# A kernel of twelve decoder sublayers: in the last feed forward stage, every second step takes its downward product in plain floats

## The edit

With `half_weights`, every step with an even number no longer rounds and splits `hid`: its downward product is one plain float product, with a copy of the downward weights that ScalarE widens from bf16 once for each pair. Odd steps stay as they were. `hid` gets 8 places.

```diff
@@ -901,7 +901,10 @@
         cslot = [st.sb(f"c{i}", [P, N]) for i in range(SLOTS)]
         gate = st.sb("gate", [P, 2, S])
         prod = st.sb("prod", [P, 2 * S])
-        hid = st.sb("hid", [P, 4, S])
+        HELD = 8 if half_weights else 4
+        hid = st.sb("hid", [P, HELD, S])
+        w_down = [st.sb(f"w_down{i}", [P, P]) for i in range(SLOTS)] if half_weights else None
+        w_whole = [st.sem(f"w_whole{i}") for i in range(SLOTS)] if half_weights else None
         hid_hi, hid_lo = st.sb("hid_hi", [P, RING, S], F32R), st.sb("hid_lo", [P, RING, S], F32R)
         outT = st.sb("outT", [P, N])
         rt = Lent(outT, cslot[2], cslot[3])
@@ -939,6 +942,14 @@
 
             return h // B // SLOTS, h // B % SLOTS, h % B
 
+        def whole(h):
+
+            return half_weights and h % 2 == 0
+
+        def rounded_until(h):
+
+            return (h + 1) // 2 if half_weights else h + 1
+
         def split_at(h):
 
             if h == DLAG + 2:
@@ -984,6 +995,8 @@
                 for turn in range(TURNS - 1):
                     for s in range(SLOTS):
                         sp.wait_ge(w_low[s], turn + 1)
+                        if half_weights:
+                            sp.wait_ge(w_whole[s], turn + 1)
                         fetch(s, turn + 1)
                         sp.wait_ge(down_done, PRE + turn * SLOTS * B + (s + 1) * B)
                         fetch_cw(s, turn + 1)
@@ -1013,7 +1026,7 @@
 
                     e, blk = divmod(g, B)
                     pe.wait_ge(hidden, g + 1)
-                    nc.tensor.matmul(acc[blk][:, :], shared[:, e, 2 * P:3 * P], hid[:, g % 4, :], start=(e == 0), stop=False)\
+                    nc.tensor.matmul(acc[blk][:, :], shared[:, e, 2 * P:3 * P], hid[:, g % HELD, :], start=(e == 0), stop=False)\
                         .then_inc(down_done, 1)
 
                 def up(h):
@@ -1032,11 +1045,17 @@
 
                 def down(h):
 
-                    _, s, blk = place(h)
+                    turn, s, blk = place(h)
                     w = (w_hi[s], None if half_weights else w_lo[s])
-                    pe.wait_ge(hid_high, h + 1)
-                    out = product(acc[blk][:, :], w, slice(2 * P, 3 * P), hid_hi[:, h % RING, :], hid_lo[:, h % RING, :], False,
-                                  h >= STEPS - B, h + 1)
+                    if whole(h):
+                        if blk == 0:
+                            pe.wait_ge(w_whole[s], turn + 1)
+                        pe.wait_ge(hidden, PRE + h + 1)
+                        out = nc.tensor.matmul(acc[blk][:, :], w_down[s][:, :], hid[:, h % HELD, :], start=False, stop=h >= STEPS - B)
+                    else:
+                        pe.wait_ge(hid_high, rounded_until(h))
+                        out = product(acc[blk][:, :], w, slice(2 * P, 3 * P), hid_hi[:, h % RING, :], hid_lo[:, h % RING, :], False,
+                                      h >= STEPS - B, rounded_until(h))
                     out.then_inc(closed if h >= STEPS - B else down_done, 1)
 
                 def turn_back(c):
@@ -1102,12 +1121,19 @@
                         act.wait_ge(hidden, g - 1)
                     nc.scalar.activation(gate[:, g % 2, :], gbank[g % AHEAD][:, :], ACT.Silu).then_inc(gated, 1)
 
+                def widen_down(s, turn):
+
+                    act.wait_ge(arrived[s], 16 * turn + 16)
+                    nc.scalar.activation(w_down[s][:, :], wslot[s][:, 2 * P:3 * P], ACT.Copy).then_inc(w_whole[s], 1)
+
                 def round_hidden(h):
 
+                    if whole(h):
+                        return
                     act.wait_ge(hidden, PRE + h + 1)
                     if h >= RING:
                         act.wait_ge(down_done, PRE + h - RING + 1)
-                    nc.scalar.activation(hid_hi[:, h % RING, :], hid[:, h % 4, :], ACT.Copy).then_inc(hid_high, 1)
+                    nc.scalar.activation(hid_hi[:, h % RING, :], hid[:, h % HELD, :], ACT.Copy).then_inc(hid_high, 1)
 
                 def take(c):
 
@@ -1133,6 +1159,8 @@
                     shared_gate(g)
                     if 1 <= g < SLOTS - 1 and not half_weights:
                         split_weights(g, 0)
+                    if g < SLOTS - 1 and half_weights:
+                        widen_down(g, 0)
                 for c in range(B):
                     act.wait_ge(cw_turned, c + 1)
                     nc.scalar.activation(cwT[:, c * S:(c + 1) * S], turn_banks[c][0:E, :], ACT.Copy).then_inc(cw_taken, 1)
@@ -1143,9 +1171,12 @@
                     nc.scalar.activation(gate[:, h % 2, :], gbank[h % 2][:, :], ACT.Silu).then_inc(gated, 1)
                     if h:
                         round_hidden(h - 1)
-                    if split_at(h) and not half_weights:
+                    if split_at(h):
                         act.wait_ge(down_done, PRE + h - DLAG - 1)
-                        split_weights(*split_at(h))
+                        if half_weights:
+                            widen_down(*split_at(h))
+                        else:
+                            split_weights(*split_at(h))
                 if followed:
                     roots_next(nc, T)
                 take(0)
@@ -1171,11 +1202,12 @@
                 for s in range(SLOTS - 1):
                     split_weights(s, 0)
                 for h in range(STEPS):
-                    pool.wait_ge(hid_high, h + 1)
-                    if h >= RING:
-                        pool.wait_ge(down_done, PRE + h - RING + 1)
-                    nc.gpsimd.tensor_tensor(hid_lo[:, h % RING, :], hid[:, h % 4, :], hid_hi[:, h % RING, :], ALU.subtract)\
-                        .then_inc(hid_low, 1)
+                    if not whole(h):
+                        pool.wait_ge(hid_high, rounded_until(h))
+                        if h >= RING:
+                            pool.wait_ge(down_done, PRE + h - RING + 1)
+                        nc.gpsimd.tensor_tensor(hid_lo[:, h % RING, :], hid[:, h % HELD, :], hid_hi[:, h % RING, :], ALU.subtract)\
+                            .then_inc(hid_low, 1)
                     if split_at(h):
                         if half_weights:
                             pool.wait_ge(down_done, PRE + h - DLAG - 1)
@@ -1193,9 +1225,9 @@
                         return
                     made.append(g)
                     dve.wait_ge(gated, g + 1)
-                    if g >= 4:
-                        dve.wait_ge(down_done, g - 3)
-                    nc.vector.tensor_tensor(hid[:, g % 4, :], ubank[g % AHEAD][:, :], gate[:, g % 2, :], ALU.mult).then_inc(hidden, 1)
+                    if g >= HELD:
+                        dve.wait_ge(down_done, g - HELD + 1)
+                    nc.vector.tensor_tensor(hid[:, g % HELD, :], ubank[g % AHEAD][:, :], gate[:, g % 2, :], ALU.mult).then_inc(hidden, 1)
                 dve.wait_ge(loaded, 16 * len(loads))
                 dve.wait_ge(scored, 1)
                 route(nc, T, rt, dve, link, score, cw, shared_product)
@@ -1218,11 +1250,13 @@
                     p = prod[:, h % 2 * S:(h % 2 + 1) * S]
                     nc.vector.tensor_tensor(p, ubank[h % 2][:, :], gate[:, h % 2, :], ALU.mult).then_inc(multiplied, 1)
                     dve.wait_ge(multiplied, h + 1)
-                    if h >= 4:
-                        dve.wait_ge(hid_low, h - 3)
+                    if h >= HELD and whole(h):
+                        dve.wait_ge(down_done, PRE + h - HELD + 1)
+                    elif h >= HELD:
+                        dve.wait_ge(hid_low, rounded_until(h - HELD))
                     elif h == 0:
                         dve.wait_ge(down_done, PRE)
-                    nc.vector.tensor_tensor(hid[:, h % 4, :], p, cslot[s][:, blk * S:(blk + 1) * S], ALU.mult).then_inc(hidden, 1)
+                    nc.vector.tensor_tensor(hid[:, h % HELD, :], p, cslot[s][:, blk * S:(blk + 1) * S], ALU.mult).then_inc(hidden, 1)
                 for c in range(B):
                     dve.wait_ge(turned_back, c + 1)
                     x = T.X[:, c * TPB:(c + 1) * TPB, :]
```

## What the kernel has to compute

```python
def _L3_ffn_ref(x, gate_w, bias, W1, W3, W2, sw1, sw3, sw2):
    X = x.reshape(-1, D)
    scores = jax.nn.sigmoid((X @ gate_w.T).astype(jnp.float32))
    _, idx = jax.lax.top_k(scores + bias[None, :], K)
    w = jnp.take_along_axis(scores, idx, axis=-1)
    w = w / jnp.clip(jnp.sum(w, axis=-1, keepdims=True), 1e-12, None)
    ...
    h = jax.nn.silu(jnp.einsum('ecd,edi->eci', xe, W1)) * jnp.einsum('ecd,edi->eci', xe, W3)
    ye = jnp.einsum('eci,eid->ecd', h, W2)
    ...
    out = yrows.reshape(-1, K, D).sum(axis=1)
    out = out + jax.nn.silu(X @ sw1.T) * (X @ sw3.T) @ sw2.T
    return out.reshape(x.shape)
```

## Where the time went without the edit

| what | value |
|---|---|
| median of 3 executions | 2444.63 us (2435.88 to 2444.80) |
| the profiled execution, its span | 2446.44 us, 2444.7 us |
| PE, DVE, ACT, POOL busy over the span | 88%, 71%, 50%, 48% |
| 2358 to 2387 us (steps of the last stage), 29.00 us long: POOL busy | 29.00 us |
| the same stretch: DVE, PE, ACT busy | 28.46, 26.26, 17.86 us |
| the same stretch: granted TensorE clock, busy share of DMA engines | 1.00, 0.71 |
| 2330 to 2437 us, mean of one: `hid_lo` on POOL, `hid` on DVE, `prod` on DVE | 1622, 1170, 678 ns |
| the same: `hid_hi` and Silu on ACT, `w_hi` on POOL | 632, 581, 968 ns |

### Its profile

How to read it: one execution, slowest core, us unless ns; L and a number is a source line. 1 busy time by engine, 2 the same in 40 slices (tenths; PEclk the granted TensorE clock), 3 DMA queues, 4 the chain that set the end, 5 groups by cost and what they waited for, 6 DMA issues and landing times. The chain is left out here.

```text
span 2444.7 us, 37814 instructions
## 1 busy us (share of the span) xinstructions
PE 2141.9 (88%) x12822; PEld 1482.2 (61%) x12822; DVE 1735.3 (71%) x3653; ACT 1214.2 (50%) x2508; POOL 1174.9 (48%) x1354
## 2 busy tenths in 40 slices
PE   6998779578999976658999999999999977869888
PEld 3666557455788854455666666666666645548655
DVE  5778678655788865665777777778766764479498
ACT  6888545223566652234444444544444433444455
POOL 5332028001699940117766776667665610004298
PEclk8999889867999988768999999999999998989899
DMA  1000015000766600012442434333433331000184
GB/s 49 2 3 2 7 48 123 7 6 21 172 154 153 155 21 20 1 68 39 89 102 74 105 72 106 76 102 82 93 91 73 83 78 41 0 1 1 41 180 108
DMA packets 64904, 161.92 MB, mean 66 GB/s; under 512 B 7995, under 2 KB 19003, under 8 KB 57416
## 3 DMA queue, kind: packets, MB, share of 16 engines
q1 hardware_dynamic: 64712, 159.50, 27.7%
HBM read 156.46 MB, written 3.01 MB: 65 GB/s over the span
## 5 line engine op out<-in xcount | busy, mean ns | idle before, releaser
L2361 PE MATMUL bank<-l2h_og,l2h_wo 128*128 128x512 f32 x512 | 260.2, 593 | 1.6 <-DVE LNT L2622 1.6
L2471 ACT ACTIVATE l2h_pr<-twin,l2h_nmx 128x512 f32<-128x512 f32 x256 | 176.0, 688 | 152.1 <-PE bank L2350 105.4
L2463 ACT ACTIVATE l2h_prT<-bank 128x512 f32<-128x512 f32 x256 | 151.6, 592 | 195.0 <-PE bank L2350 195.0
L1177 POOL TENSOR_TENSOR l1m_hid_lo<-l1m_hid,l1m_hid_hi 128x512 fp32r<-128x512 f32 x128 | 209.5, 1657 | 46.4 <-ACT l1m_hid_hi L1110 46.1
L2625 DVE TENSOR_REDUCE l2h_nmx<-twin 128x2 f32<-128x1024 f32 x128 | 156.0, 1219 | 93.3 <-PE twin L2339 93.2
L2700 POOL TENSOR_TENSOR l2h_vs<-l2h_vg 128x256 f32<-128x256 f32 x256 | 192.9, 753 | 20.3 <-DVE l2h_vg L2598 20.3
L2598 DVE TENSOR_TENSOR l2h_vg<-bank,l2h_gv 128x512 f32<-128x512 f32 x256 | 174.6, 682 | 34.4 <-POOL l2h_vs L2700 21.8
L2610 DVE TENSOR_TENSOR l2h_og<-bank,l2h_gt 128x512 f32<-128x512 f32 x256 | 172.8, 678 | 3.8 <-PE bank L2361 2.7
L2695 POOL TENSOR_TENSOR l2h_plain<-l2h_plain,l2h_rotated 128x512 f32<-128x512 f32 x64 | 82.5, 1289 | 172.9 <-DVE l2h_rotated L2591 172.9
L2350 PE MATMUL bank<-ident,l2h_pr 128*128 128x128 f32 x1024 | 160.8, 280 | 0.0
L2350 PEld LDWEIGHTS bank<-ident,l2h_pr 128*128 128x128 f32 x1024 | 116.7, 140 | 66.8 <-issue 43.1
(11 more groups left out here) (608 smaller groups left out, 5940.1 us busy)
## 6 DMA issues: line engine op xcount, KB each, us to landing
l2h_gt<-l2m_gate_rows SPq DMA_DIRECT2D x128, 512.0 KB, 7.4
l1m_c<-l1m_weights SPq DMA_DIRECT2D x62, 512.0 KB, 6.5
l3m_c<-l3m_weights SPq DMA_DIRECT2D x30, 512.0 KB, 6.6
l0m_c<-l0m_weights SPq DMA_DIRECT2D x14, 512.0 KB, 6.7
l1m_w<-in_l1m_pairs SPq DMA_DIRECT2D x32, 192.0 KB, 6.5
l2h_fresh<-in_l2m_wqkv SPq DMA_DIRECT2D x8, 768.0 KB, 4.3
l2h_wo<-in_l2m_wo SPq DMA_DIRECT2D x8, 512.0 KB, 3.8
l0m_w<-in_l0m_pairs SPq DMA_DIRECT2D x8, 192.0 KB, 5.7
```

What stands on the lines that cost most here:

```text
L1177: nc.gpsimd.tensor_tensor(hid_lo[:, h % RING, :], hid[:, h % 4, :], hid_hi[:, h % RING, :], ALU.subtract)\
L2361: nc.tensor.matmul(ybank[:, :], wo[s][:, e, :], og[:, e % 4, :], start=(e == 0), stop=(e == E - 1))\
L2463: nc.scalar.activation(prT[:, j // 2 % 2, h, :, j % 2 * P:(j % 2 + 1) * P], tbank[:, :].rearrange("p (c q) -> p c q", c=TPB), ACT.Copy).th ...
L2471: nc.scalar.activation(pr[:, h, :], sbank[:, h, :], ACT.Exp, bias=nmx[:, k % 2, h:h + 1], accum_out=rs[:, g % 2, t, h:h + 1]).then_inc(exp ...
```

## Expected

The prediction took TensorE and VectorE, each near 6.4 us for four steps, as bounds and allowed 6.6 us. With 9 us less over 59 intervals and about 1 us in the tail, 2444.6 less 10 gave 2434.6 us, range 2426 to 2443.

## Measured

New time over old: 0.9962, so close to no change.

The changed kernel takes 2431.69 us (median of 8, 2427.27 to 2441.53) against 2442.07 us (median of 8, 2435.88 to 2444.80): 10.4 us less, a ratio of 0.9962 with a 95% interval of 0.9945 to 0.9980. The forecast was 2434.6 us, within 2426 to 2443 us; it had taken 10 us off the 2444.6 us that the first three executions gave.

The account below looks back on a forecast made before the run.

Parts of the forecast that it names:

- TensorE's work for four steps: Last stage, after the change: 16 times 0.23 and twice 0.86 us, put near 6.4 us.
- VectorE's work for four steps: Last stage: `prod` four times at 0.71 us, `hid` twice about 0.7 and twice about 1.07, some 6.4 us.
- GpSimd's work for four steps: Last stage: two subtractions of about 1.3 us and a cast of 0.97, 3.6 us in all.
- The allowance for two full engines that wait for each other: Last stage: TensorE and VectorE, both near 6.4 us for four steps, wait at times; 6.6 us taken, 1.65 a step.
- The 59 intervals: Last stage, step 4 to step 63: 106.5 us before, 97.4 us after, 9 us less.
- The tail: End of the last stage, behind the last `hid`: a little shorter, about 1 us.
- The way to a slower kernel: Last stage: added TensorE work at clock 0.80, 59 intervals take 118 us, ending at 2456 us; slower by over 0.5%: 0.06.
- The smaller gain of 3 us: Last stage: dear and cheap steps each held by another engine, only 3 us less; no chance of its own given.

## Afterwards

### Why the prediction was right

**The main cause.** The last stage was held by GpSimd, which took the rest that rounding leaves (a subtraction) in every step and was busy for 29.00 of 29.00 us, and by VectorE, slowed beside it (28.45 of 29.00): its product with the tokens' weights, `hid`, took 1.17 us in the mean where it takes 0.69 alone. The change takes half of the subtractions away, and four steps go from 7.25 to 6.40 us. With the plain product in place but all rounding and subtraction put back, the kernel took 2440.5 us, the time of before (2440.1 us in the same series); with nothing changed but eight places for `hid` in place of four it took 2441.4 us. With all of the rounding kept and half of the subtractions left out it took 2423.6 us. So the gain is that of the spared subtractions.

How the 7.25 us divide is not shown by a run. GpSimd's own work for four steps, four subtractions of 1.30 us and a cast of weights of 0.97, makes 6.2 us; the other 1.1 us or so are recorded inside its subtractions, 1.62 us each in the mean, while VectorE's `hid` has its turn. A subtraction left out saves both, and no run takes away the one without the other.

**What gives part of it back.** With the same subtractions spared and two cheap fp32r products kept in place of the plain one, four steps took 6.07 us and the kernel 2423.6 us. Of the 1.18 us that the relief is worth for four steps, the dearer product takes 0.33 back. With the plain product in every step it takes nearly all of it: 7.15 us for four steps, 2439.1 us.

**The terms of the forecast.**

- TensorE's work for four steps, put at 16 times 0.23 and twice 0.86, near 6.4 us. As written this makes 5.4 us: the count is wrong. Two even steps have four fp32r products each and two odd steps six, which is 20, and 20 times 0.23 and twice 0.86 make the 6.4 us that the forecast used. Measured: 6.40 us, with TensorE busy for 29.00 of 29.00 us.
- VectorE's work for four steps, put at some 6.4 us and a little more: this was too much. In the changed kernel it was busy for 26.85 of 29.00 us, which is 5.9 us for four steps. The forecast had two of four `hid` at 1.07 us and two at 0.7; the mean was 0.82 us.
- GpSimd's work for four steps, put at 3.6 us: it was busy for 19.66 of 29.00 us, 4.3 us for four steps, as a subtraction took 1.68 us in the mean with what it waits inside, and not 1.3. It had room for that.
- The allowance for two full engines that wait for each other, 6.6 in place of 6.4 us: this step was wrong. There was no second full engine; TensorE alone sets the pace.
- The 59 intervals from the start of `prod` (VectorE's product of gate and up) in step 4 to that in step 63: 97.4 us forecast, 96.6 measured, 106.5 before. The steady pace was faster than forecast, but the first four of these steps took 8.72 us. The granted clock was 0.61 there. Against the 1.65 us a step of the forecast, the first four took 2.1 us more and the other 55 took 2.9 us less. That the sum came so near is in part luck: the needless allowance and the slow first steps, which the forecast did not have, nearly cancel.
- The tail, from the start of the last `prod` to the start of TensorE's last product: 4.32 us before, 3.88 after, 0.4 us less where about 1 was forecast.

**The way to a slower kernel**, TensorE at a clock of 0.80 for the whole stage, did not come: the clock was 1.00 in the steady part, as before. From step 4 on it was low only in the first steps, behind a wait for token weights. The smaller gain of 3 us, with dear and cheap steps each held by another engine, did not come either: TensorE was full through both.

The forecast took both the gain and the price from spacings of single instructions and not from the busy shares. GpSimd at 100% said only where relief pays; how much was bounded by adding up the next two engines. One of these sums, TensorE's, was the answer once its products are counted right; the other, VectorE's, was 0.5 us too high.

### What to carry to other kernels

When work is moved from a full engine to another, write down the time for one round of the loop for every engine after the move, with the dearer form's own spacing. The largest sum is the new pace, and the mix that balances the two engines is the one to look for: half of the steps in the dear form gave 0.4%, all of them gave nothing. An engine that is slowed by a neighbour counts in that sum with its time when undisturbed, as far as the neighbour becomes idle: with half of the subtractions gone, VectorE's `hid` fell from 1.17 to 0.82 us in the mean, and with all gone to 0.69.

### What the runs showed of the hardware

**A VectorE operation with two SBUF inputs and a GpSimd subtraction take turns.** The VectorE operation took 0.69 us alone, the subtraction 1.30 us. In the changed kernel one of each began at the same moment (timeline of VectorE and of GpSimd):

```profile
2379.81 1.30 POOL L1209 TENSOR_TENSOR l3m_hid_lo<-l3m_hid,l3m_hid_hi 128x512 fp32r<-128x512 f32 x1 [0.38 <-ACT l3m_hid_hi L1136]
2379.81 1.84 DVE L1259 TENSOR_TENSOR l3m_hid<-l3m_prod,l3m_c 128x512 f32<-128x512 f32 x1
```

GpSimd ends after 1.30 us and VectorE 0.54 us after that, so most of the VectorE operation was done behind the other one. `prod`, which reads one of its inputs from PSUM, took 0.68 us beside a running subtraction as well. The Trainium skill, SBUF — State Buffer, section "SBUF: two separate sides", states that a VectorE operation with two SBUF inputs and a GpSimd operation that reads SBUF take turns on a shared pair of ports, under a lock held for the whole instruction. The trace agrees that they take turns. But before the change, where every subtraction met a `hid`, the two together came round every 1.69 us (chain of waits before):

```profile
2373.48 1.31 POOL l3m_hid_lo L1177
2375.18 1.31 POOL l3m_hid_lo L1177
2376.87 1.31 POOL l3m_hid_lo L1177
```

As 0.69 and 1.30 us make 1.99, about 0.3 us of the two recorded lengths do not keep the other out. Part of that lies in the records: on VectorE alone a `hid` recorded with 0.69 us is followed by the next operation after 0.61 us. What the rest is, no run shows.

**The plain float product costs 3.7 times an fp32r product of the same size**, 0.86 against 0.23 us for 512 columns. The Trainium skill, FP8 and Floating Point Precision, section "TensorE Precision Notes", gives four passes through the array for a true fp32 product; the trace is near that, at 3.7.

**Behind a wait the clock can be low, and not in every execution.** Around step 4 every kernel waits for the token weights of a pair. In the changed kernel's profile the clock was low behind it (stretch, length, busy times, granted clock):

```profile
2315.00:2319.00 4.00, 1.41 (x6) 0.80 (x5) 0.43 (x1) 1.12 (x2) 1.26 (x1) 1.00 1.00 225
2319.00:2323.00 4.00, 2.80 (x7) 1.90 (x7) 2.74 (x5) 0.69 (x2) 0.00 (x0) 0.57 0.99 219
2323.00:2327.00 4.00, 4.00 (x11) 2.81 (x10) 2.94 (x3) 1.22 (x3) 2.19 (x2) 0.58 1.00 213
```

TensorE was busy for 1.41 of 4.00 us, and its clock over the 8 us behind that was 0.57 to 0.58 in the mean. In 2319.40 to 2324.40 us it was 0.51, the lower of its two levels, 1.2 GHz. The same four steps in the kernel with the plain product in every step:

```profile
2319.86:2326.10 6.24, 5.50 (x19) 3.53 (x20) 5.36 (x9) 1.99 (x4) 0.00 (x0) 1.00 1.02 226
```

They took 6.2 us at a clock of 1.00, against 8.7 us at 0.61, though TensorE has more to do in them. In the profiles of the six kernels the clock of these four steps was 0.60 or 0.61 in three, 0.76 in that of before, and 1.00 in two, while VectorE's wait just ahead of them was 2.6 to 4.0 us, and 3.5 us in one of the two at full clock. So the length of the wait alone does not decide it, and what does is not shown. These four steps differ by 2.5 us between the two profiles, a quarter of what the change brings; the steady part is the better place to compare.
